# Recurrent block with a gated feed-forward on eight cores: another order for the first weight load, the prefix units, the prefix gates and the first weight sum

## What was changed

Four edits. GpSimd issues the first gate half as soon as the first token tile has landed, and the first up half behind the first tile's normalisation. All 16 prefix units, their squares and loads stand two slots earlier. The three gate steps of the prefix move from slots 38, 40 and 42 to 36, 37 and 40, and the scaling of the prefix values becomes a stage of its own in slot 41. In the last quarter of a group VectorE forms the next group's `S1` ahead of the first h product instead of behind it.

```diff
-    order += [("decay_0", 0), ("warm", 13), ("stats", 0), ("norm", 0), ("gate_load", 0), ("tr", 0), ("warm", 6),
-              ("stats", 1), ("norm", 1), ("up_load", 0), ("tr", 1), ("warm", 3),
+    order += [("decay_0", 0), ("warm", 13), ("gate_load", 0), ("stats", 0), ("norm", 0), ("up_load", 0), ("tr", 0),
+              ("warm", 6), ("stats", 1), ("norm", 1), ("tr", 1), ("warm", 3),
...
     for i in range(16):
-        slots[5 + 2 * i].append(("px_sq", i))
-        slots[7 + 2 * i].append(("px", i))
+        slots[max(4, 3 + 2 * i)].append(("px_sq", i))
+        slots[5 + 2 * i].append(("px", i))
         if i % 2 == 1 and i // 2 + 2 < 8:
-            slots[7 + 2 * i].append(("px_load", i // 2 + 2))
+            slots[5 + 2 * i].append(("px_load", i // 2 + 2))
...
-    slots[38] += [("px_gates_0", 0)]
-    slots[40] += [("px_gates_1", 0)]
-    slots[42] += [("px_gates_2", 0)]
+    slots[36] += [("px_gates_0", 0)]
+    slots[37] += [("px_gates_1", 0)]
+    slots[40] += [("px_gates_2", 0)]
+    slots[41] += [("px_scale", 0)]
...
                     v.tensor_tensor(out=t16[5][:], in0=t16[1][:], in1=pw[:, 4:4 + NCH],
                                     op=OP.mult).then_inc(dve_pstep, 1)
+
+                elif stage == "px_scale":
                     v.wait_ge(dve_pstep, 9)
                     v_all = bass.AP(kvp, 64, [[NCH * 128, 128], [128, NCH], [1, 64]])
...
                     elif q == 3:
+                        if following:
+                            v.wait_ge(pe_m5, 2 * w + 2)
+                            S1(g + 1)
                         v.wait_ge(act_silu, 4 * g + 2)
                         v.wait_ge(dve_add, 4 * w + 4)
                         h_of(g, 2, 2, m5[1][:], sg[1])
-                        if following:
-                            v.wait_ge(pe_m5, 2 * w + 2)
-                            S1(g + 1)
...
                 if stage == "gate_load":
+                    if i == 0:
+                        g.wait_ge(ld_x[0], 16)
                     load_gate(i)
```

## The program it belongs to

```python
xn = _layernorm(x, axis=-1)                       # x: 4 x 4096 x 1024

# recurrent part, width 64
q, k, v = xn @ Wq, xn @ Wk, xn @ Wv
gates = sigmoid(xn @ Wg + bg)
S = decay * S + (k_t * g_t)[:, :, None] * (v_t * g_t)[:, None, :]
out_t = einsum('bd,bde->be', q_t, S)
s = outs @ Wo + bo

# feed-forward, hidden width 3072, integer weights times 1/127
gate = einsum('bsd,hd->bsh', xn, wg)
up = einsum('bsd,hd->bsh', xn, wu)
h = silu(gate) * up
g = silu(einsum('bsh,dh->bsd', h, wd))

return x + s * g
```

## Baseline

| | |
|---|---|
| time, median of 3 | 536.26 us (536.26 to 537.76) |
| the profiled execution's own time | 537.05 us |
| its span, slowest core (core 2) | 534.3 us, mean granted clock 0.994 |
| spans of the eight cores | 529.4 to 534.3 us |
| PE busy | 515.2 us (96%) |
| DVE, ACT, POOL busy | 338.7, 178.8, 99.0 us |

### One profiled run, no edit

The page is one execution under the profiler, slowest core; times in us unless marked ns, Lnnn a source line. Parts: engine busy times, 40 slices in busy tenths (PEclk is TensorE's granted clock), DMA queues, the critical chain, the costliest instruction groups (busy, mean ns, idle before and its releaser), DMA issues.

```text
span 534.3 us, 8655 instructions; the slowest of 8 cores (529.4 to 534.3 us)
## 1 busy us (share of the span) xinstructions
PE 515.2 (96%) x2770; PEld 244.3 (46%) x2770; DVE 338.7 (63%) x654; ACT 178.8 (33%) x282; POOL 99.0 (19%) x173
## 2 busy tenths in 40 slices
PE   4799999999999899999999999999999999999996
PEld 2365544445554344445554444444444444444442
DVE  4766676666666763765355367676676778967444
ACT  2433454554443220423101244333333333121111
POOL 2726322323226110111000031111111100000000
PEclk9899999999999899999999999999999999999999
DMA  8999999999999664452222254554554510032342
GB/s 221 211 141 156 167 139 158 161 165 156 159 164 201 106 158 99 147 189 79 80 80 79 82 117 79 85 83 77 82 82 79 81 29 0 2 126 91 119 138 79
DMA packets 28075, 62.04 MB, mean 116 GB/s; under 512 B 3135, under 2 KB 3263, under 8 KB 28032
## 3 DMA queue, kind: packets, MB, share of 16 engines
q0 software_dynamic: 18672, 36.19, 44.4%
q1 hardware_dynamic: 9216, 25.17, 14.7%
q10 hardware_dynamic: 144, 0.14, 0.2%
HBM read 89.28 MB, written 8.39 MB: 183 GB/s over the span
## 4 chain that ended last, share of the span: by engine, by line
PE 93%; DMA 3%; DVE 1%; issue 1%; POOL 0%; DVEq 0%; ACT 0%; ACTq 0%; POOLq 0%
PE bank L389 52%; PE bank L446 16%; PE bank L461 14%; PE bank L562 2%; DMA gu<-wgu 2%; PE bank L375 2%; PE bank L382 1%; PE bank L581 1%; DMA xs<-xtm 1%; PE bank L544 1%; PE bank L524 1%; PE bank L470 1%; PE bank L586 1%; PE bank L570 1%; PE bank L616 1%
## 5 line engine op out<-in xcount | busy, mean ns | idle before, releaser
L389 PE MATMUL bank<-xs,S_w 128*128 128x512 f16 x552 | 140.7, 381 | 0.0
L389 PE MATMUL bank<-xnT,gu 128*128 128x512 f16 x368 | 95.3, 382 | 1.5 <-DVE S_w L650 1.4
L446 PE MATMUL bank<-wd,hT 128*128 128x512 f16 x384 | 85.5, 379 | 0.0
L389 PEld LDWEIGHTS bank<-xs,S_w 128*128 128x128 f16 x552 | 52.2, 98 | 60.7 <-issue 1.1
L1140 POOL DMA_DIRECT2D gu<-wgu x48 | 26.2, 545 | 260.4 <-PE bank L389 247.2
L945 DVE TENSOR_TENSOR bank<-bank,m 128x512 f32<-128x512 f32 x46 | 32.2, 699 | 52.0 <-PE bank L389 52.0
L446 PEld LDWEIGHTS bank<-wd,hT 128*128 128x128 f16 x384 | 37.2, 98 | 43.6
L389 PEld LDWEIGHTS bank<-xnT,gu 128*128 128x128 f16 x368 | 34.5, 98 | 43.0 <-issue 4.7
L668 DVE SCALAR_TENSOR_TENSOR hT<-bank,sg_all 128x512 f16<-128x512 f32 x69 | 46.5, 688 | 6.1 <-PE bank L389 5.7
L953 DVE TENSOR_TENSOR m<-bank,m 128x512 f32<-128x512 f32 x46 | 31.8, 692 | 27.4 <-PE bank L389 26.3
L389 PE MATMUL bank<-xs,gu 128*128 128x512 f16 x184 | 47.3, 380 | 0.0
(11 more groups left out here) (145 smaller groups left out, 621.6 us busy)
## 6 DMA issues: line engine op xcount, KB each, us to landing
gu<-wgu POOLq DMA_DIRECT2D x96, 256.0 KB, 6.8
xr<-xtm SPq DMA_DIRECT2D x16, 512.0 KB, 3.8
out<-xr SPq DMA_DIRECT2D x32, 256.0 KB, 2.3
xs<-xtm SPq DMA_DIRECT2D x12, 512.0 KB, 5.6
wd<-wdt POOLq DMA_DIRECT2D x24, 256.0 KB, 11.3
xr<-xpfm POOLq DMA_DIRECT2D x8, 512.0 KB, 12.1
wd<-xtm SPq DMA_DIRECT2D x4, 512.0 KB, 12.9
wa<-wall POOLq DMA_DIRECT2D x1, 388.0 KB, 10.4
```

Source lines behind the costliest of these rows:

```text
L389: mm = pe.matmul(out=out[:], lhsT=weight(d), rhs=moving(d), start=(start and d == 0), stop=(d == 3), skip_group_check=True)
L446: mm = pe.matmul(out=bank[2 * (i % 2) + dh][:], lhsT=hT[:, hcols(hc, (i % 8) * 128, 128)], rhs=wd[:, hc * 1024 + dh * 512:hc * 1024 + dh * ...
```

## Timing with the edit

About level: a run takes 0.28% less time than it did.

The changed kernel took 535.21 us against 537.06 us for the kernel before (medians of 20 executions each). The ratio is 0.9972, 95% interval 0.996 to 0.9985: 0.8 to 2.1 us faster, 1.5 us as the middle value. The forecast was 4.0 us. The ratio leaves out the executions in which one die ran at a lower clock, two of the kernel before (614 and 621 us) and one of the changed kernel (594 us).

The account below looks back on a forecast made before the run. TensorE was taken to bound the kernel, busy 515.2 of 534.3 us, so only idle time and slow matmuls could be won. Start 1.7 plus prefix part 2.3 made 4.0 us, to 532.3 us, range 530.2 to 534.8.

Parts of the forecast that it names:

- The early first weight half frees the first full product: Start: gate weights issued at about 8.2 land near 18.8; first full product, then limited by tile 3's copy, starts 2.1 us sooner.
- The third product: Start: plain product 1, held by VectorE's unmoved chain of statistics, comes at about 28.4 us instead of 30.43.
- the shared DMA engines: Start: weights now share the DMA engines with the tiles, perhaps costing 0.3 us of the gain.
- The gain of 2.0 us: Start: gain counted for plain product 1, before taking off perhaps 0.3 us for weights and tiles sharing DMA engines.
- The strongest way to the other side: Early weights delay tiles 1 to 3, prefix work delays VectorE's sums, or clock lost longer: 536.5 us; chance of slower 0.03.
- The prefix part brings 2.3 us: Slots 36 to 43: S0's 1.3 us and weight-sum 1.2 us waits; about 2.5 us removed, 2.3 us in the sum.
- The wait behind the scaling: Slots 36 to 43: the 1.22 us scaling may cost 0.2 us in its new quarter.
- Moving the first weight sum: Slots 36 to 43: sum goes ahead of an h product, counted within about 2.5 us removed; matters only there.

## Afterwards

### Why the prediction was wrong

The sum was 1.7 us from the start, where the first weight half was to be issued sooner, and 2.3 us from the prefix part, where small VectorE steps stood ahead of a weight sum and of the product that gives the starting state. The second term held, the first had the wrong sign.

- **The early first weight half frees the first full product.** Right on the core shown. It was said to start 2.1 us sooner there, held then by the copy of tile 3. It started 2.24 us sooner (19.23 instead of 21.47), with the full clock. On the mean of the cores it was only 0.8 us.
- **The third product (the first one with the second weights) then follows at about 28.4 us instead of 30.43, because VectorE's statistics do not move, less 0.3 us for the shared DMA engines.** This is the step that failed. The statistics did move. The early weights put the two DMA queues side by side while four tiles were still to come: from 12 to 16 us the tiles had moved 1.21 MB and now moved 0.69 MB, while the weights' queue took 49.2% of the engines' time. Tile 7 landed at 25.5 instead of 22.6 us on the mean of the cores, VectorE's later steps waited behind its statistics, the transposes of tiles 6 and 7 behind those, and the third product, which stands behind these transposes in TensorE's order, started at 31.0 instead of 28.6. The cost put at 0.3 us measured 2.3 us at that product, more than all that the first product gained. In the Trainium skill, "DMA: Bandwidth & Descriptors", section "Queues, rings and completion order", each DMA engine goes round robin between the queues that have work, packet by packet. The trace agrees: from 12 to 16 us the tiles' queue had 187 packets and 60.5% of the engines' time, the weights' queue 147 packets and 49.2%.
- **The gain of 2.0 us was read from a core that had lost the clock.** On that core the third product started at 30.43 us before, with a granted clock of 0.83 from 20 to 30 us; the slow matmuls alone made it 1.7 us later (2.90 + 2.60 us against 1.89 + 1.89). Six of the eight cores kept the full clock, and their third product started at 28.0 on the mean: ahead of the 28.4 that was forecast. On the cores at full clock the changed kernel had it at 30.4.
- **The strongest way to the other side** was that early weights delay tiles 1 to 3, or that the cores lose the clock for longer. The cause of the first was named, its place was not: tile 3 landed as before (12.0 against 12.1 us on the mean), tile 5 was 3.4 us late and tiles 6 and 7 2.8 and 2.9 us. VectorE met the delay at tiles 6 and 7 on the core shown, because its own work had kept it busy past the landing of tile 5. The clock fell on two cores in the first 45 us before and on three after, and with everything but the start edit on four, so nothing ties it to the start edit.
- **The prefix part brings 2.3 us.** Right. From 160 to 200 us TensorE's idle time, most of it in front of the weight sum and of the starting-state product, fell from 2.5 to 0.5 us; with the prefix edits alone the kernel took 534.84 us against 536.70, ratio 0.9959 (0.9945 to 0.9973). The wait behind the scaling was put at 0.2 us and was 0.5.
- **Moving the first weight sum** ahead of a product of the feed-forward was counted in with the gate steps. Alone it took away 0.9 us of waits and shortened the stretch by 0.6 us; with the gate steps moved nothing was left for it to do there. The prediction held that it matters only there; in the second half of the tokens it took another 0.4 us off the groups (154.8 to 154.3 us, on all cores), with the prefix edits or without.

The main cause of the outcome: the gain of the prefix edits was partly given back at the start, where the first weights, issued 2.5 us sooner on the mean (7.3 against 9.8 us), took DMA time from the tiles and moved tile 7 from 22.6 to 25.5 us. With everything but the start edit the kernel took 533.54 us against 536.94 (ratio 0.9933, 0.9911 to 0.9955); with the start edit alone 537.41 against 536.94 (1.0014, 0.9998 to 1.003); with both, 0.9972.

What stays open: the exact size of the start's cost. On the cores at full clock the first group of chunk pairs starts 2.0 us later with the start edit alone and 2.2 us with the whole change. The time went up by only 0.5 us between the medians of the start edit alone, and by 2.1 us when one takes the ratio of the whole change from that of all but the start edit (0.9972 less 0.9933, each against its own runs of the kernel before). The time is that of the slowest core, and so moves with the clock as well; the mean span over all cores, in the executions that the ratios count, says 1.0 us (533.0 against 532.1) and 1.6 us (530.7 against 529.1). A side effect of the late start may show on one core (core 1): ScalarE waited 18.6 us for prefix tiles between 43 and 160 us, 13.5 before, and TensorE 1.7 us in two places behind it. It was not tested by a run.

### What to carry to other kernels

A load issued earlier is not free when another queue is filling the DMA engines: count what the other queue loses for as long as both are busy, and follow it to the tiles that land in that time, not to the first ones. Look for what comes after the consumer that is freed, also where it stands behind the late data only by the order of the program. Read a gain from several cores: one that had lost the clock promises time that the edit does not give. Short chains of small vector operations are cheapest in a quarter where the engine idles; here, once they were out of the way, the order of two larger ones was worth 0.4 us.

### What the runs showed of the hardware

- Two active queues split the DMA engines about evenly in time: from 12 to 16 us on core 2, 63.3% for the weights and 47.8% for the tiles with the start edit alone, 60.5% (tiles) and 49.2% (weights) with the whole change. On single cores of these two executions the weights' share was 38 to 66%.
- They do not split the bytes that land evenly: the weights' queue, which turns 32-bit integers into 16-bit floats on the way, landed 0.30 MB in the 4 us in which the tiles' queue moved 0.57 MB; the tiles' queue by itself moved 1.22 MB. The weights are twice as long at their source, so there it was 0.60 MB against 0.57.
- The time between issue and first bytes is long while the other queue is full: for weights issued at 7.61 us (core 2 after) the queue shows no packet from 8 to 12 us, while the tiles' queue had 96.1% of the engines' time.
